# Attention stage of a four-stage f32 kernel: batch outermost, every product as high and low halves, output of 16 heads summed in PSUM

## The diff under test

Stage D is written anew; stage E is adapted where it touches it. The loop goes over 32 units, batch outermost: unit n is head n % 16 of batch n // 16, with 4 steps. V is projected for two heads at once. Q, K, V, P and the heads' output are each kept as a high half (ScalarE copies it out of PSUM) and a low half (VectorE subtracts the high half from PSUM); weights are split on GpSimd, 256 columns at a time, each behind the reciprocal of a step. P times V goes by key tiles when a unit's four tiles of P are turned. The output projection of 16 heads is summed in PSUM and added to X once for each batch. The sums of squares of the two RMS norms come from mean and variance on VectorE. The loops are unrolled. In stage E the units of batch 0 come first.

```diff
-        def pair_steps(pair, first=False, last=False):      # TensorE before
-            for m in range(16):
-                    scores(N + 1, g + (n == 7), (n + 1) % 8, (m + 1) // 8 % 2)
-                    project(g + 1, n, 1 - p)
-                turn(N, n)
-                    values(N - 1, g - (n == 0), (n - 1) % 8, (m - 1) // 8)
-                    project_out(pair - 1, m)
+            def scores(N):
...
+                for x, y in PRODUCTS:
+                    nc.tensor.matmul(PS[:, N % 2, 0:w], QK_HL[x][:, n % 2, 0, i * P:w], QK_HL[y][:, n % 2, 1, 0:w],
+                                     start=x + y == 0, stop=False)
...
+            def values(n, half):
...
+                for j in (2 * half, 2 * half + 1):
+                    at = PT_SLOT * (n % 2) + PT_ROW * j
+                    for x, w in PRODUCTS:
+                        ins = nc.tensor.matmul(PS[:, 4, j * P:S], V_HL[x][:, m % 2, j, p * P:(p + 1) * P],
+                                               PT_HL[w][:, at + j * P:at + S], start=j + x + w == 0,
+                                               stop=j == QT - 1 and x == 1, skip_group_check=True)
...
+            def project_out(n):
...
+                for t in range(QT):
+                    for x, w in PRODUCTS:
+                        ins = nc.tensor.matmul(PS[:, 6 + t // 2, t % 2 * D:(t % 2 + 1) * D],
+                                               AOT_HL[x][:, t * P:(t + 1) * P], WP[m % 2][w][:, w_at:w_at + D],
+                                               start=n % H == 0 and t % 2 == 0 and x + w == 0,
+                                               stop=n % H == H - 1 and x == 1, skip_group_check=True)
...
+            for N in range(QT * HEADS):                       # TensorE after
+                n, i = N // QT, N % QT
+                turn(N)
+                if i == 2 and n + 2 < HEADS:
+                    piece("v", n + 2)
+                if N + 2 < QT * HEADS:
+                    scores(N + 2)
+                if i < 2 and n + 1 < HEADS:
+                    piece("qk"[i], n + 1)
+                if i < 2 and n > 0:
+                    values(n - 1, i)
+                if i == 3 and n > 0:
+                    if n == 1:
+                        pe.wait_ge(sem("x_low"), 2)
+                    project_out(n - 1)
+            values(HEADS - 1, 0)
+            values(HEADS - 1, 1)
+            pe_e_tokens(pe, 0, 0)
+            project_out(HEADS - 1)
...
+            for N in range(QT * HEADS):                       # ScalarE after
+                n, i = N // QT, N % QT
+                if N + 1 < QT * HEADS:
+                    exps(N + 1)
+                pt_high(N)
+                if i == 2 and n > 0:
+                    aot_high(n - 1)
+                if i < 2 and n + 1 < HEADS:
+                    piece_high("qk"[i], n + 1)
+                if i == 2 and n + 2 < HEADS:
+                    piece_high("v", n + 2)
...
+            def reciprocal(N):                                # VectorE after
...
+                nc.vector.reciprocal(rinv[:, N % 8:N % 8 + 1], rowsum[:, N % 8:N % 8 + 1])\
+                    .then_inc(sem("d_rinv"), 1)
+                dve.wait_ge(sem("d_rinv"), N + 1)
+                nc.vector.tensor_scalar(PB1[:, N % 4, 0:w], PB1[:, N % 4, 0:w], rinv[:, N % 8:N % 8 + 1], None,
+                                        ALU.mult).then_inc(sem("d_norm"), 1)
...
+            for N in range(QT * HEADS):
+                n, i = N // QT, N % QT
+                if last:
+                    piece_low(*last)
+                last = None
+                if N + 1 < QT * HEADS:
+                    reciprocal(N + 1)
+                pt_low(N)
+                if i == 2 and n > 0:
+                    aot_low(n - 1)
+                if N + 2 < QT * HEADS:
+                    maxes(N + 2)
+                if i < 2 and n + 1 < HEADS:
+                    last = ("qk"[i], n + 1)
+                if i == 2 and n + 2 < HEADS:
+                    last = ("v", n + 2)
+                if n == H + 1 and i < 2:
+                    accumulate(0, i)
+                if n == H + 2 and i == 3:
+                    mean_squares(0)
...
+            for N in range(QT * HEADS):                       # GpSimd after
+                pool.wait_ge(sem("d_rinv"), min(N + 2, QT * HEADS))
+                if (N // QT, N % QT) in STEP_PART:
+                    split(*PARTS[STEP_PART[N // QT, N % QT]])
```

More of the change, by code:

```diff
@@ L41 @@
 HT_RING = 5
+PAIR_WORDS = 2 * 2 * D + 2 * D + 2 * D
+QKV_WORDS = 3 * 2 * D
+PT_ROW = 384
+PT_SLOT = 3 * PT_ROW + S
+PT_WORDS = PT_SLOT + 3 * P + 4 * PT_ROW
+PAIRS = B * H // 2
+HEADS = B * H
 def wait(eng, sem, value):
@@ L115, in program, with sets @@
-        sb("A_42624_to_43008", [P, ARENA - 42624])
+        def sets(stack, parts):
+            at, made = 0, {}
+            for name, start, shape in parts:
+                if start > at:
+                    stack.enter_context(nc.sbuf_tensor(f"before_{name}", [P, start - at], F32))
+                made[name] = stack.enter_context(nc.sbuf_tensor(name, [P] + shape, F32R))
+                at = start
+                for n in shape[:1] if len(shape) == 1 else [shape[0] * shape[1]] if len(shape) == 2 else \
+                        [shape[0] * shape[1] * shape[2]]:
+                    at = at + n
+            if at < ARENA:
+                stack.enter_context(nc.sbuf_tensor(f"after_{parts[-1][0]}", [P, ARENA - at], F32))
+            return made
@@ new lines, in program @@
+        with ExitStack() as only_d:
+            made = sets(only_d, [
+                ("WP_high0", 0, [PAIR_WORDS]), ("WP_low0", 2048, [PAIR_WORDS]),
+                ("AOT_high", 10496, [S]), ("AOT_low", 11008, [S]),
+                ("WP_high1", 12288, [PAIR_WORDS]), ("WP_low1", 14336, [PAIR_WORDS]),
+                ("XTD_high", 16384, [KD, T]), ("XTD_low", 18432, [KD, T]),
+                ("QK_high", 20480, [2, 2, S]), ("QK_low", 22528, [2, 2, S]),
+                ("V_high", 24576, [2, QT, D]), ("V_low", 26624, [2, QT, D]),
+                ("PT_high", 28672, [PT_WORDS]), ("PT_low", 28672 + PT_WORDS, [PT_WORDS])])
@@ new lines, in program @@
+        WP = [[made[f"WP_{n}{i}"] for n in HL] for i in range(2)]
+        AOT_HL, XTD_HL, QK_HL, V_HL, PT_HL = ([made[f"{v}_{n}"] for n in HL] for v in ("AOT", "XTD", "QK", "V", "PT"))
+        made = sets(ctx, [
+            ("W1_high2", 0, [W1_CHUNK]), ("W1_low2", 768, [W1_CHUNK]),
+            ("W1_high3", 1536, [W1_CHUNK]), ("W1_low3", 2304, [W1_CHUNK]),
+            ("XT_high", 16384, [KD, T]), ("XT_low", 18432, [KD, T]),
+            ("HT_high", 20480, [HT_RING, S]), ("HT_low", 23040, [HT_RING, S]),
+            ("W1_high0", 39424, [W1_CHUNK]), ("W1_low0", 40192, [W1_CHUNK]),
+            ("W1_high1", 40960, [W1_CHUNK]), ("W1_low1", 41728, [W1_CHUNK])])
@@ L117, in cut @@
+        W_HL = [[made[f"W1_{n}{i}"] for n in HL] for i in range(4)]
+        XT_HL, HT_HL = ([made[f"{v}_{n}"] for n in HL] for v in ("XT", "HT"))
         def cut(at, words, dt=F32):
@@ L283, in program @@
         N_IT = TT + N_TILES0
+        EXP_NEG, GATED = range(1, 3)
         LOGITS, TOP1, ONE_HOT, RANKS, TILE_TABLE, SLOTS = range(1, 7)
@@ L590, in sp_c @@
             sp_d(sp)
+        LN, Z_USED, DECAYS = range(1, 4)
+        KH_READY, QT_READY, QK_USED = range(1, 4)
         C_LOADS = 16 * 10
@@ L941, in add @@
                         X[:, 2 * u:2 * u + 2, :], ALU.add))
-            dve_norm(dve, own, 3, add)
-            dve_d(dve, own)
+            dve_d(dve, own, add)
+        PIECES = [("q", 0), ("k", 0), ("v", 0), ("v", 1)]
+        for n in range(HEADS - 1):
+            PIECES += [("q", n + 1), ("k", n + 1)] + ([("v", n + 2)] if n + 2 < HEADS else [])
+        PIECE = {piece: at for at, piece in enumerate(PIECES)}
+        PIECE_BANK = [5, 2, 3, 4]
+        PARTS = [(m, part) for m in range(2) for part in ("q0", "k0", "v0", "v1", "q1", "k1")]
@@ new lines, in program @@
+        STEP_PART = {}
+        for n in range(HEADS):
+            for i in range(QT):
+                a = n // 2
+                m, part = (a + 2, ("q0", "k0", "q1", "k1")[i]) if n % 2 else \
+                    (a, ("o0", "o1")[i]) if i < 2 else (a + 2, ("v0", "v1")[i - 2])
+                if m < PAIRS:
+                    STEP_PART[n, i] = len(PARTS)
+                    PARTS.append((m, part))
+        PART = {part: at for at, part in enumerate(PARTS)}
+        PART_AT = {"q0": 0, "k0": 256, "q1": 512, "k1": 768, "v0": 1024, "v1": 1280, "o0": 1536, "o1": 1792}
@@ L970, in sp_d @@
                     .then_inc(sem("ln_w_in"), 16)
-            load_head(2, 0)
-            load_head(3, 1)
             load_wo(0)
[L974 to L978, removed]
+            for m in range(2, PAIRS):
+                load_qkv(m)
+                load_wo(m - 1)
+            load_wo(PAIRS - 1)
             def load_chunk(c):
-                wait(sp, sem("e_w_split"), c - 2)
```

(171 more changed lines are left out.)

468 lines of the change are left out of this document (230 added, 238 removed).

## What the kernel has to compute

```python
b, s, d = hidden_states.shape          # (2, 512, 256); H, HD = 16, 128
x = hidden_states
h = rmsnorm(x, ln1_w)
q = (h @ wq).reshape(b, s, H, HD)
k = (h @ wk).reshape(b, s, H, HD)
v = (h @ wv).reshape(b, s, H, HD)
scores = jnp.einsum('bqhd,bkhd->bhqk', q, k) / np.sqrt(HD)
causal = jnp.tril(jnp.ones((s, s), bool))
scores = jnp.where(causal, scores, -1000000000.0)
attn = jax.nn.softmax(scores, axis=-1)
ao = jnp.einsum('bhqk,bkhd->bqhd', attn, v).reshape(b, s, H * HD) @ wo
x = x + ao
h = rmsnorm(x, ln2_w)
# then 16 experts (6 of them weighted per token) and a shared one, on h:
g = jnp.einsum('td,eid->eti', t, eg_w)
u = jnp.einsum('td,eid->eti', t, eu_w)
hh = jax.nn.silu(g) * u
routed = jnp.einsum('eti,edi,te->td', hh, ed_w, cw)
```

## Where the time went without the edit

| | before |
|---|---|
| time, median of 3 runs | 1153.23 us (1150.71 to 1153.71) |
| the profiled execution's own time | 1153.1 us |
| its span | 1151.3 us |
| PE (TensorE) busy | 1004.2 us, 87% |
| PEld (weight loads) busy | 722.6 us, 63% |
| DVE (VectorE) busy | 565.6 us, 49% |
| ACT (ScalarE) busy | 367.2 us, 32% |
| POOL (GpSimd) busy | 196.4 us, 17% |

### One profiled run, no edit

The page is one execution under the profiler, slowest core; times in us unless marked ns, Lnnn a source line. Parts: engine busy times, 40 slices in busy tenths (PEclk is TensorE's granted clock), DMA queues, the critical chain, the costliest instruction groups (busy, mean ns, idle before and its releaser), DMA issues. The chain is left out here.

```text
span 1151.3 us, 16073 instructions
## 1 busy us (share of the span) xinstructions
PE 1004.2 (87%) x5523; PEld 722.6 (63%) x5536; DVE 565.6 (49%) x1292; ACT 367.2 (32%) x785; POOL 196.4 (17%) x128
## 2 busy tenths in 40 slices
PE   7057887999982998769999999999999689999995
PEld 4013445566651344448888888888888468888884
DVE  5254754422225455744555555555555565444445
ACT  3003553221220602334433333343343342222222
POOL 1000000200004073031211112111110304433320
PEclk9658998899995999969999999999999999999998
DMA  9992019301113000001000001000000204333411
GB/s 255 145 122 76 3 44 388 118 10 42 46 42 129 1 1 1 1 0 38 15 24 14 23 15 35 23 14 23 14 23 27 80 1 149 105 119 110 132 39 37
DMA packets 43299, 71.38 MB, mean 62 GB/s; under 512 B 5152, under 2 KB 29968, under 8 KB 43248
## 3 DMA queue, kind: packets, MB, share of 16 engines
q1 hardware_dynamic: 39392, 64.64, 21.4%
q0 software_dynamic: 1264, 4.06, 1.0%
q10 hardware_dynamic: 2592, 2.00, 0.7%
HBM read 61.35 MB, written 9.34 MB: 61 GB/s over the span
## 5 line engine op out<-in xcount | busy, mean ns | idle before, releaser
L1161 ACT ACTIVATE A<-PS,negmax 128x128 f32<-128x128 f32 (+3 forms) x128 | 67.6, 528 | 203.5 <-DVE negmax L1204 188.5
L1219 DVE COPY A<-PS 128x128 f32<-128x128 f32 (+3 forms) x128 | 62.9, 491 | 95.3 <-PE PS L1055 94.5
L1067 PE MATMUL PS<-A 128*128 128x128 f32 x640 | 92.5, 275 | 0.1
L1046 PE MATMUL PS<-A 128*128 128x128 f32 (+3 forms) x256 | 90.0, 434 | 0.0
L1817 DVE TENSOR_REDUCE negmax<-PS 128x1 f32<-128x128 f32 (+3 forms) x128 | 58.9, 485 | 60.5 <-PE PS L1618 60.4
L1067 PEld LDWEIGHTS PS<-A 128*128 128x128 f32 x640 | 81.6, 192 | 1.5 <-DVE A L1219 0.3
L1323 PE MATMUL PS<-XT_high,W_high 128*128 128x512 f32 x200 | 78.1, 391 | 0.5 <-DVE XT_low L1421 0.5
L1323 PE MATMUL PS<-XT_low,W_high 128*128 128x512 f32 x200 | 77.8, 389 | 0.0
L1323 PE MATMUL PS<-XT_high,W_low 128*128 128x512 f32 x200 | 77.8, 389 | 0.0
L1204 DVE TENSOR_REDUCE negmax<-PS 128x1 f32<-128x128 f32 (+3 forms) x128 | 62.3, 487 | 31.1 <-PE PS L1048 30.0
L1283 ACT ACTIVATE A<-PS 128x512 f32<-128x512 f32 x50 | 29.9, 598 | 142.6 <-PE PS L1323 141.2
(11 more groups left out here) (255 smaller groups left out, 2053.4 us busy)
## 6 DMA issues: line engine op xcount, KB each, us to landing
A<-in_w_chunks SPq DMA_DIRECT2D x25, 384.0 KB, 3.3
A<-in_L_w_gate_up SPq DMA_DIRECT2D x8, 1024.0 KB, 13.4
A<-qk_parts SPq DMA_DIRECT2D x24, 256.0 KB, 14.9
A<-in_w_qkv SPq DMA_DIRECT2D x16, 384.0 KB, 3.0
A<-in_L_w_down SPq DMA_DIRECT2D x8, 512.0 KB, 12.3
A<-cw_rows SPq DMA_DIRECT2D x8, 512.0 KB, 4.1
qk_parts<-A SPq DMA_DIRECT2D x8, 384.0 KB, 10.9
A<-in_w_o SPq DMA_DIRECT2D x8, 256.0 KB, 2.6
```

The lines of the kernel that those rows point to most:

```text
L1046: nc.tensor.matmul(PS[:, n % 2, 0:w], QKT[p][:, 0, b * S + i * P:b * S + w], QKT[p][:, 1, b * S:b * S + w], start=True, stop=False)
L1067: ins = nc.tensor.matmul(PS[:, 4 + b, i * P:(i + 1) * P], VH[p][:, 4 * b + j, :], PTS1[:, n % 2, j * P:(j + 1) * P], start=j == 0, stop=j ...
L1161: nc.scalar.activation(PB1[:, i, 0:(i + 1) * P], PS[:, n % 2, 0:(i + 1) * P], ACT.Exp, bias=negmax[:, n:n + 1], accum_out=rowsum[:, n:n + ...
L1219: nc.vector.tensor_copy(PTS1[:, n % 2, 0:w], PS[:, 2 + n % 2, 0:w]).then_inc(sem("d_pt"), 1)
```

## Measured

New time over old: 0.976, so faster.

The changed kernel takes 1124.96 us (median of 4 runs, 1124.25 to 1127.0), the kernel before 1153.47 us (median of 4, 1150.71 to 1153.96): a ratio of 0.976 (95% interval 0.974 to 0.978), 28.5 us less. The forecast was 1098 us, a gain of 55 us.

A forecast was written before the change was run, and what follows sets the result against it. The prediction took TensorE to set the pace in the fourth stage. From 1153 us it took off 36 for the loop, 12 for the tail and 7 for the start, giving 1098 us, range 1076 to 1130.

The forecast's parts named there:

- the sign: Whole kernel: the change makes it faster, chance 0.94; same 0.02, slower 0.04.
- the one named: Fourth stage: TensorE sets the pace, so its columns decide; three split products cost three quarters of one f32 product.
- the term of 10.4 us a unit: TensorE, one head and batch: columns 8.5 us, transposes 1.1, about 10 ns for each of 74 instructions, together 10.4 us.
- The fear that a 128-wide split product might cost as much a column as f32: TensorE's split products narrower than 512: at f32's cost a column for 128-wide ones, about 30 us of gain would go.
- The allowance of 0.5 us a unit for VectorE: Fourth stage: VectorE's passes, about 9.2 us a head, hold TensorE back a little, from 10.4 to 10.9 us.
- the strongest counter-case: Fourth stage: VectorE's order serialises with exponentials, GpSimd's splits add 1.5 us; 32 units take 445 us, kernel 1194; slower 0.04.
- The loop in sum: Fourth stage, 32 units: 10.9 us each, 349 us in all in place of 385, 36 us less.
- The start: Ahead of the loop: batch 0's first scores no longer wait for batch 1 and f32 projections, 7 us less.
- the tail: Last transposes to first gate product, 20.5 us before: batch 0 finishes long before, only a short tail stays, 12 us less.

## Review

### Why the forecast had the sign right and the size wrong

The kernel got 28.5 us faster (1153.5 to 1125.0), and a gain of 55 was forecast. **The main cause of the gain is the one named: TensorE set the pace, and scores, P times V, the V and the output projection went from f32 to three split products.** With these four put back to f32 and all the rest of the rebuild kept, the kernel took 1158.1 us, 0.4% more than the kernel before. The split is worth 33 us, and everything else together costs 5.

**The step that failed: the cost of a product on TensorE, the term of 10.4 us a unit (one head of one batch).** It was columns at 0.42 ns and 10 ns for each of 74 instructions, against 12.0 before (384.0 us over 32; the forecast has 385). A unit measured 11.60 us. TensorE waits once in it, 0.42 us on record and 0.7 by the starts, so its work is 10.9 us: 1.3 over the 9.6 of columns and transposes, 18 ns an instruction and not 10. Products of 256 columns cost what was forecast (0.12 us apart, 0.107 by columns). The 0.5 us too little are, as estimates from the starts: 0.1 us for the 18 products of 512 columns, 0.23 apart and 0.213 by columns; 0.2 us for the 128-wide ones, which follow each other no faster than weights are loaded (three take 0.29 us, 0.16 by columns); and 0.2 us for three of the four mask products, which take 0.13 us each for 128 columns (0.36 us from the start of one to the second product behind it, 0.23 of them a 512-wide product). An f32 product costs its four passes and next to nothing beside them (0.86 us at 512 columns, 0.43 at 256, 0.22 at 128), where three split products take 0.69, 0.36 and 0.29. So the four products gave 1.12 us a unit, by the run that put them back, where columns alone say 1.92. The fear that a 128-wide split product might cost as much a column as f32, 0.22 us, and take 30 us of the gain, did not come true: it took 0.11 us at most, and the two sets of three in a unit are 0.26 us over their columns, some 8 us in all.

**The allowance of 0.5 us a unit for VectorE was near in size and wrong in reason.** TensorE did wait, 0.42 us a unit on record and 0.7 by the starts, but not because VectorE was full. One PSUM bank takes every projected piece of Q, K and V; K's must be copied by ScalarE and subtracted by VectorE (1.4 us) before V's products may start, and TensorE has less than that to do. With GpSimd's splits cut to one column, VectorE had 0.2 us less for each of 128 scalings, and a unit stayed at 11.60 us. With K moved forward on TensorE and its low half moved forward on VectorE the wait was gone, yet a unit only fell to 11.52 us, as the softmax chain (maximum, exponential, scaling of P) then held the last tile's transposes. So the strongest counter-case (VectorE's chain and GpSimd's hold on it making the kernel slower) did not happen, though the chain is no more than 0.1 us a unit behind.

**The loop in sum** was forecast 36 us shorter, and is 16.3 shorter (384.0 to 367.7 us): +31.2 from the split, and 14.9 given back by the new order of work, which the forecast did not have as a cost. The wait (32 x 0.42 = 13.4 us on record) is large enough for most of those 14.9; that is worked out from the trace, and no run shows it, since with the wait taken away another came up.

**Start and tail.** The start was forecast 7 us shorter and is 10.0 shorter (6.4 to 10.0 in the profiles of kernels alike there); from the loop's last transposes to the first gate product of the experts 12 us were forecast and 10.5 came (8.3 to 10.5). The sizes fit the mechanism, that the additions to R after every tile and the wait for both batches are gone; no run moved either alone.

**What the forecast left out: stage E, the experts, got 7.9 us longer.** It begins with batch 0 while VectorE still has the second norm of batch 1 in hand. The first logits are copied 3.9 us after they are there, the first products of the hidden layer wait 3.81 us for it, and three more waits follow, 7.9 us in all where there were 3.05. Later TensorE's granted clock was at the 1.2 GHz level for some 3.3 us (512 columns every 0.43 us in place of 0.23), another 1.6 us, with no run to show why; and 1.0 us are transposes that used to lie ahead of it. Three quarters of what the earlier start of stage E had won went back so. This was read from the two traces; no run moved the logits alone.

In sum: the loop 20 us less gain than forecast, the tail with stage E 9 less, the start 3 more.

### What to carry to other kernels

Three split products in place of one f32 product pay on TensorE by their width: a fifth at 512 columns, a sixth at 256, nothing or less at 128, where the load of weights is the floor. Price a product from the spacing of starts at its own width. Read a wait of TensorE from the starts around it or from the weight load's row, since the end of a recorded matmul hides part of it (0.42 us on record, 0.7 by the starts). Where one PSUM bank passes from piece to piece, compare its way through two engines with what TensorE has to do meanwhile. When a stage starts earlier, look at which engine still holds the last work of the stage before: the first links of the new stage queue behind it.

### What was not expected of the hardware

A split product of 128 columns came every 0.11 us and one of 256 every 0.12: halving the columns from 256 to 128 saved next to nothing, while 256 against 512 halved the time (0.12, 0.23).

VectorE's scaling of P in SBUF took 499 ns for 128 columns and 692 for 512 with GpSimd splitting weights at the same time, and 293 and 493 without: a fixed 0.2 us, and none of it on the path of the changed kernel.
